# A gated state-space stage re-blocked: four chunks at a time, with a dense state

**Profiler page.** The page is one execution under the profiler, slowest core; times in us unless marked ns, Lnnn a source line. Parts: engine busy times, 40 slices in busy tenths (PEclk is TensorE's granted clock), DMA queues, the critical chain, the costliest instruction groups (busy, mean ns, idle before and its releaser), DMA issues.

```text
span 1877.0 us, 28890 instructions
## 1 busy us (share of the span) xinstructions
PE 1740.0 (93%) x10712; PEld 1419.1 (76%) x10712; DVE 1228.1 (65%) x2039; ACT 752.1 (40%) x1379; POOL 682.6 (36%) x482
## 2 busy tenths in 40 slices
PE   5997999898999999998969969998989999999988
PEld 2886677787777777776948857777877777777778
DVE  4233788654578877887743348885545788878857
ACT  3333454333433333333634334543343333333335
POOL 0353443100035555454414534341001455555534
PEclk9998999999999999999979999999999999999989
DMA  3332010001222222221023320000022222222200
GB/s 110 94 118 112 18 35 1 1 1 63 78 86 94 90 91 91 91 90 34 13 68 99 112 100 17 35 1 1 1 85 70 89 91 93 91 92 91 90 18 24
DMA packets 50014, 120.94 MB, mean 64 GB/s; under 512 B 6082, under 2 KB 10692, under 8 KB 49236
## 3 DMA queue, kind: packets, MB, share of 16 engines
q1 hardware_dynamic: 49876, 119.10, 19.3%
HBM read 116.39 MB, written 2.69 MB: 63 GB/s over the span
## 4 chain that ended last, share of the span: by engine, by line
PE 70%; DVE 10%; POOL 7%; issue 5%; ACT 5%; DMA 2%; SPq 1%; POOLq 0%; DVEq 0%; ACTq 0%
PE ps L531 28%; PE ps L588 6%; PE ps L862 6%; PE ps L612 5%; PE ps L858 5%; PE ps L838 4%; PE ps L800 3%; PE ps L848 3%; POOL silu_g L441 3%; PE ps L567 2%; POOL rb L459 2%; POOL fw_lo L426 2%; PE ps L717 2%; PE ps L718 2%; PE ps L698 2%
## 5 line engine op out<-in xcount | busy, mean ns | idle before, releaser
L417 POOL TENSOR_TENSOR w_in_lo<-w_raw,w_in_hi 128x1024 fp32r<-128x1024 f32 x32 | 76.6, 2394 | 449.1 <-ACT w_in_hi L906 449.1
L531 PE MATMUL ps<-xnT_hi,w_in_hi 128*128 128x512 f32 x512 | 226.9, 443 | 3.9 <-DVEq L320 3.9
L531 PE MATMUL ps<-xnT_hi,w_in_lo 128*128 128x512 f32 x512 | 203.6, 398 | 0.0
L531 PE MATMUL ps<-xnT_lo,w_in_hi 128*128 128x512 f32 x512 | 202.6, 396 | 0.0
L1633 DVE SCALAR_TENSOR_TENSOR ssm_state<-ssm_state,pdec,ps 64x64 f32<-64x64 f32 x448 | 125.2, 279 | 106.1 <-PE ps L848 100.6
L459 POOL TENSOR_TENSOR rb<-ra,rb 128x512 f32<-128x512 f32 x80 | 118.1, 1476 | 200.0 <-DVE rb L1475 199.9
L1596 DVE TENSOR_TENSOR_SCAN lmat<-dec,ident 128x512 f32<-128x512 f32 x128 | 170.6, 1333 | 3.9
L1291 DVE TENSOR_TENSOR hid<-ps,silu_g 128x512 f32<-128x512 f32 (+1 forms) x80 | 55.2, 690 | 171.2 <-POOL silu_g L441 106.5
L493 POOL TENSOR_TENSOR yt<-yg,sz 128x512 f32<-128x512 f32 x64 | 81.7, 1277 | 226.2 <-DVE yg L1642 226.2
L531 PE MATMUL ps<-xnT_hi,fw_hi 128*128 128x512 f32 x312 | 126.9, 407 | 8.6 <-DVE fw_lo L1309 3.9
L1605 DVE TENSOR_TENSOR xw<-x_tok,lmat 128x512 f32<-128x512 f32 x64 | 128.8, 2013 | 6.0 <-issue 0.4
(11 more groups left out here) (188 smaller groups left out, 4600.7 us busy)
## 6 DMA issues: line engine op xcount, KB each, us to landing
dec<-dec_dram SPq DMA_DIRECT2D x64, 512.0 KB, 3.7
w_raw<-in_w_in SPq DMA_DIRECT2D x32, 512.0 KB, 4.4
pdec<-dec_dram SPq DMA_DIRECT2D x128, 128.0 KB, 2.9
fw_raw<-in_fw SPq DMA_DIRECT2D x40, 384.0 KB, 3.1
w_out<-in_w_out SPq DMA_DIRECT2D x3, 2048.0 KB, 8.8
w_raw<-in_w_qkv SPq DMA_DIRECT2D x8, 768.0 KB, 4.3
comb<-comb_dram SPq DMA_DIRECT2D x8, 512.0 KB, 3.6
w_out<-in_w_o SPq DMA_DIRECT2D x2, 2048.0 KB, 10.2
```

The costliest lines, as they stand in the source:

```text
L531: mm = nc.tensor.matmul(out, left(l, k), right(r, k), start=(j == 0), stop=(j == len(steps) - 1))
```

**Timings so far.**

| what | value |
|---|---|
| time, median of 3 runs | 1886.28 us (1884.67 to 1887.5) |
| profiled execution, own time / span | 1878.73 us / 1877.0 us |
| TensorE (PE) busy | 1740.0 us, 93% |
| VectorE (DVE), ScalarE (ACT), GpSimd (POOL) busy | 1228.1 us (65%), 752.1 us (40%), 682.6 us (36%) |
| share of PE in the chain that ended last | 70%; DVE 10%, POOL 7%, issue 5%, ACT 5% |
| L1605 DVE weighting of x, 64 times | 128.8 us, mean 2013 ns |
| L1633 DVE state advance, 448 times | 125.2 us, mean 279 ns |
| L1596 DVE decay scan, 128 times | 170.6 us, mean 1333 ns |
| mean granted TensorE clock | 0.969 of full |

**Reference program.**

```python
# layer 1, mixer: H = 32 heads, P = N = 64, inner width 2048
zxbca = xn @ W_in.T
x_t, z_t, b_t, c_t, a_log = split(zxbca)
decay = exp(-exp(a_log))                       # one number per token and head
def step(states, (xt, bt, ct, dec)):
    states = states * dec + xt[..., None] * bt[..., None, :]
    yt = einsum('bhpn,bhn->bhp', states, ct) + xt * D
y = scan(step) * silu(z_t)
y = (y - mean(y)) * rsqrt(var(y) + eps) * gamma + beta
s = y @ W_out.T
x = x + s * silu(ffn1(xn))
```

**Modification.**

- SSM on TensorE: the per-chunk weave is replaced by blocks. A half-unit now runs: project x and b of the next one, transpose x, all products within chunks, project c, transpose b, all products with carried states, project z, scores, all state updates.
- A state update is two matmuls of 64 columns, one on each half of the array's columns, instead of one of 128 columns, so only the two 64x64 blocks that are used are computed. The state is stored dense as 128x64, with a slot for each of the 7 chunk borders. The product with the state is two 64x64 matmuls on diagonal quarters of the array instead of one of 128x128.
- The decay to the chunk's end is no longer taken out of the decay matrix and multiplied into x in token order (`x_weighted`); a suffix product is made once per batch entry on GpSimd, loaded by DMA, and multiplied into b before its transpose (`b_weighted`). The state advance is one VectorE instruction per chunk in place of two.
- The drains after feed-forward 1 and after the SSM are gone. Single waits stand in their place, and the first steps of the output projection are placed beside the last half-unit.
- The two rows `gamma @ W_out` and `beta @ W_out`, made in the first phase by 16 matmuls and sent through DRAM, are now summed on VectorE in feed-forward 1 of the first entry and spread by a matmul with ones.
- Some buffers shrink to one half-unit, and the ring of split y tiles has 3 slots in place of 4.

```diff
-                def ssm_update(u, m, c):
-                    if c % 4 == 0:
-                        pe.wait_ge(s_btok.sem, s_btok.done(u))
-                        pe.wait_ge(s_xw.sem, s_xw.done(u))
...
-                    nc.tensor.matmul(ps[:, 7, 0:P], b_tok[:, c, :], xw[:, c, :], start=True, stop=True).then_inc(s_up.sem, 1)
+                def unit_updates(u):
+
+                    pe.wait_ge(s_btok.sem, s_btok.done(u))
+                    pe.wait_ge(s_xtok.sem, s_xtok.done(u))
+                    pe.wait_ge(s_st.sem, s_st.done(state_index(u - 1, 3)))
+                    for j in range(4 - u % 2):
+                        for h in range(2):
+                            q = slice(64 * h, 64 * h + 64)
+                            mm = nc.tensor.matmul(ps[q, 7, j * 64:(j + 1) * 64], b_tok[:, j, q], x_tok[:, j, q], start=(j == 0), stop=True,
+                                                  skip_group_check=True)
+                    mm.then_inc(s_up.sem, 1)
+
+                def unit_intra(u):
+
+                    pe.wait_ge(s_xtok.sem, s_xtok.done(u))
+                    pe.wait_ge(s_mt.sem, s_mt.done(2 * u + 1))
+                    pe.wait_ge(s_yg.sem, s_yg.done(u - 1))
+                    for j in range(4):
+                        toks = slice(j * P, (j + 1) * P)
+                        for h in range(2):
+                            q = slice(64 * h, 64 * h + 64)
+                            mm = nc.tensor.matmul(ps[q, 6, toks], x_tok[:, j, q], mt1[:, h, toks], start=(j == 0), stop=(u % 2 == 0 and j == 0),
+                                                  skip_group_check=True)
+                    mm.then_inc(s_i.sem, 1)
+
+                def unit_from_states(u):
+
+                    pe.wait_ge(s_cp.sem, s_cp.done(u))
+                    for j in range(4):
+                        c = 4 * (u % 2) + j
+                        if c == 0:
+                            continue
+                        pe.wait_ge(s_st.sem, s_st.done(state_index(u, j - 1)))
+                        for h in range(2):
+                            q = slice(64 * h, 64 * h + 64)
+                            mm = nc.tensor.matmul(ps[q, 6, j * P:(j + 1) * P], ssm_state[q, c - 1, :], cTp[q, j * P:(j + 1) * P], start=False, stop=True,
+                                                  skip_group_check=True)
+                    mm.then_inc(s_y.sem, 1)
...
                 def ssm_unit(u):
 
                     ahead = u < 2 * HP * (b + 1) - 1
-                    for j in range(4):
...
-                        ssm_update(u, m, c)
-                        ssm_outputs(u, m, c)
-                        if ahead and j == 2:
-                            unit_scores(u + 1)
+                    if ahead:
+                        project_x(u + 1)
+                        project_b(u + 1)
+                        x_turn(u + 1)
+                    unit_intra(u)
+                    if not ahead:
+                        project_z(u)
+                        unit_from_states(u)
+                        return
+                    project_c(u + 1)
+                    b_turn(u + 1)
+                    unit_from_states(u)
+                    project_z(u)
+                    unit_scores(u + 1)
+                    unit_updates(u + 1)
```

VectorE in the SSM phase, the carried state and the weighting:

```diff
+                def b_weighted(u):
+
+                    dve.wait_ge(wdec_in, 32 * (u + 1))
+                    dve.wait_ge(s_b.sem, s_b.done(u))
+                    dve.wait_ge(s_trb.sem, s_trb.done(u - 1))
+                    nc.vector.tensor_tensor(bTw[:], ps[:, 0, :], wdec[:], ALU.mult).then_inc(s_bw.sem, 1)
...
+                def unit_states(u):
+
+                    dve.wait_ge(s_up.sem, s_up.done(u))
+                    dve.wait_ge(s_y.sem, s_y.done(u - 2))
+                    for j in range(4 - u % 2):
+                        c = 4 * (u % 2) + j
+                        if c > 0:
+                            dve.wait_ge(s_st.sem, s_st.done(state_index(u, j - 1)))
+                        made = ps[:, 7, j * 64:(j + 1) * 64]
+                        if c == 0:
+                            ins = nc.vector.tensor_copy(ssm_state[:, 0, :], made)
+                        else:
+                            ins = nc.vector.scalar_tensor_tensor(ssm_state[:, c, :], ssm_state[:, c - 1, :], pdec[:, (c + 1) * P - 1:(c + 1) * P],
+                                                                 made, ALU.mult, ALU.add)
+                        ins.then_inc(s_st.sem, 1)
...
+                    unit_states(u)
+                    if u == 2 * HP * (b + 1) - 1:
+                        return
+                    b_weighted(u + 1)
+                    decay_scan(u + 1, 0)
+                    decay_scan(u + 1, 1)
+                    c_decayed(u + 1)
                     add_skip(u)
+                    decayed_scores(u + 1, 0)
+                    decayed_scores(u + 1, 1)
```

TensorE at the borders of the stage:

```diff
-                end_phase(pe, b, 4)
...
                 u = 2 * b * HP
+                for hf in range(2):
+                    pe.wait_ge(f_hid.sem, f_hid.done(2 * (b * NF + NF - 1) + hf))
                 project_x(u)
+                project_b(u)
                 project_c(u)
                 x_turn(u)
-                project_b(u)
+                b_turn(u)
+                for hf in range(2):
+                    pe.wait_ge(f_sum.sem, f_sum.done(2 * b + hf))
                 unit_scores(u)
-                b_turn(u)
+                unit_updates(u)
                 for u in range(2 * b * HP, 2 * (b + 1) * HP):
                     ssm_unit(u)
-                end_phase(pe, b, 5)
-
                 out_proj1(b)
...
-                    if b == 0 and c == NC // 2:
-                        pe.wait_ge(w_out_in, 16)
-                        for t in range(NT):
-                            mm = nc.tensor.matmul(ps[0:2, 0, 0:DM], gamma_beta[:, t, :], w_out[:, t, :], start=(t == 0), stop=(t == NT - 1))
-                        mm.then_inc(affine_mm, 1)
```

More of the change, by code:

```diff
@@ L51 @@
 XZBC = 4 * P
+YSLOTS = 3
+STATES = NC - 1
+SUFFIX = 8
 SH = 32
@@ L57 @@
 SPLITS = ((0, 0), (0, 1), (1, 0))
-PHASES = 7
+PHASES = 5
 CONSTS = 9
@@ L212, in build @@
         pdec = shared("pdec", [P, T])
+        wdec = shared("wdec", [P, HALF])
         ssm_early_end = nc.sbuf_base
+        bT = shared("bT", [P, HALF])
+        bTw = shared("bTw", [P, HALF])
         w_in.append([shared(f"w_in_{s}1", [P, KT, XZBC], F32R) for s in ("hi", "lo")])
-        bT = shared("bT", [P, HALF])
         cT = shared("cT", [P, HALF])
-        cTp = shared("cTp", [P, T])
-        b_tok = shared("b_tok", [P, NC, P])
+        cTp = shared("cTp", [P, HALF])
+        b_tok = shared("b_tok", [P, 4, P])
         xT = shared("xT", [P, 2, HALF])
[L220 to L223, removed]
+        x_tok = shared("x_tok", [P, 4, P])
+        mt1 = shared("mt1", [P, 2, HALF])
+        ys_start = nc.sbuf_base
+        ys = [shared(f"ys_{s}", [P, YSLOTS, HALF], F32R) for s in ("hi", "lo")]
         y_sum = [shared("y_sum", [P, T]), shared("y_sqsum", [P, T])]
@@ L245, in build @@
         wo = [shared(f"wo_{s}", [P, NT, DM], F32R) for s in ("hi", "lo")]
-        ys = [shared(f"ys_{s}", [P, 4, HALF], F32R) for s in ("hi", "lo")]
         shift = shared("shift", [P, 2, DM])
         sg1 = shared("sg1", [P, 2, DM])
-        assert nc.sbuf_base <= sums_start
+        assert nc.sbuf_base <= ys_start
         done.close()
@@ L357, in _ @@
                     ffn_weights(b, k, a["fw0"][F0[k]])
[L358 to L364, removed]
                     if k == SHARED_TILES:
@@ L397, in _ @@
                         sp.dma_start(dec[:], dec_dram[0, 2 * h:2 * h + 2, toks].partition_broadcast(P)).then_inc(dec_in, 16)
-                        sp.wait_ge(s_st.sem, s_st.done(4 * (u - 2) + 3))
+                        sp.wait_ge(s_bw.sem, s_bw.done(u - 1))
+                        for k in range(2):
+                            sp.dma_start(wdec[64 * k:64 * k + 64, :],
+                                         dec_dram[2, 2 * h + k:2 * h + k + 1, toks].broadcast_to([64, HALF])).then_inc(wdec_in, 16)
+                        sp.wait_ge(s_st.sem, s_st.done(STATES * (n - 1) + (3, STATES - 1)[hf]))
                         for k in range(2):
@@ L481, in _, with decay_suffix @@
                 end_phase(pool, b, 3)
+                def decay_suffix():
+                    w = dec_w[:].rearrange("p (c t) -> p c t", t=P)
+                    pool.wait_ge(s_dec.sem, s_dec.done(b))
+                    nc.gpsimd.memset(w[:, :, P - 1:P], 1.0)
+                    nc.gpsimd.tensor_copy(w[:, :, 0:P - 1], dec_t[:].rearrange("p (c t) -> p c t", t=P)[:, :, 1:P]).then_inc(suffix_step, 1)
+                    for k in range(SUFFIX - 1):
+                        reach = 1 << k
+                        pool.wait_ge(suffix_step, SUFFIX * b + k + 1)
+                        nc.gpsimd.tensor_tensor(w[:, :, 0:P - reach], w[:, :, 0:P - reach], w[:, :, reach:P], ALU.mult).then_inc(suffix_step, 1)
+                decay_suffix()
```

(98 more changed lines are left out.)

166 lines of the change are left out of this document (60 added, 106 removed).

**Forecast.** TensorE was taken to bound the SSM stage; 54 us there, 38 at its borders and 10 at the start sum to 102 us, less 5 kept back for new waits, giving 1789 us, between 1767 and 1818 us.

**After the run.** Change in run time: -3.2%.

| | before | after |
|---|---|---|
| time, median of 4 runs | 1885.47 us (1882.74 to 1887.5) | 1824.47 us (1821.39 to 1828.0) |
| ratio, 95% interval | | 0.9678 [0.9655, 0.9701] |
| span of the profiled execution | 1877.0 us | 1825.9 us |
| busy: PE, DVE, ACT, POOL | 1740.0, 1228.1, 752.1, 682.6 us | 1678.8, 1082.6, 757.6, 665.3 us |
| mean granted TensorE clock | 0.969 | 0.962 |

One execution of a later run, 2712.11 us with a clock of 0.557 from end to end, is left out wherever that run is compared.

A forecast was written before the change was run, and what follows sets the result against it.

The forecast's parts named there:

- That TensorE bounds the stage and VectorE's savings buy only slack: SSM stage: TensorE fills a half-unit of about 11.5 us without a gap; VectorE has slack, so its savings gain no time.
- The stage, 54 us: SSM stage: cheaper updates and products in blocks take 0.85 us less per half-unit, 54 us over 64.
- the products at 3.0 us a half-unit: SSM blocks per half-unit: updates 0.7, products within chunks 1.2, products with states 1.1 us, 3.0 in all.
- The start, 10 us: First phase: the 9.11 us of affine matmuls, with a wait for their weights, leave the chain; about 10 us go.
- The borders, 38 us: SSM entry and exit without drains: about 8 us less on entry and 11 on exit, 38 us over two entries.
- The 5 us kept back "for new waits": Allowance of 5 us for the suffix product on GpSimd, affine sums in feed-forward 1 and three y slots.

**Why the prediction was wrong, and where it was right.**

The kernel went from 1885.5 to 1824.5 us. The main cause is TensorE's stream in the SSM stage: two half-units take 21.28 us where they took 23.30, 64 us over the kernel, and in the steady part neither chain of waits has a wait in it. Most of that remains when the smaller updates are taken back, and the order of the work decides it. With the same matmuls put back between projection parts, nothing else changed, the kernel took 1904.75 us, 80 us more than the changed kernel and more than the kernel before. With only the state update put back on the whole array, still in its block, it took 1834.54 us, 10 to 15 us more; so the halved columns are the smaller part. What the quarter-array product with the state is worth by itself was not run; in blocks it costs 0.255 us a pair, and a whole-array product of the same 128 columns 0.27. One product with a state of zeros in every eight is no longer made.

The prediction was 1789 us, 1767 to 1818, from three sums: 54 us from the SSM stage, 38 us from its borders, 10 us at the start of the kernel, less 5 kept back for new waits.

- That TensorE bounds the stage and VectorE's savings buy only slack: right. VectorE lost 145.5 us of busy time in all, and the chain after is TensorE alone in the steady part of the stage.
- The stage, 54 us: right in direction and low, 64 us measured. The half-unit before was 11.65 us and not about 11.5, a slip of subtraction that the sum does not use. It priced the products at 3.0 us a half-unit, and they take 2.49, one product with a state fewer in two half-units among the reasons; it left out that the projection matmuls behind a block of small products take longer (1.60 us for six, 1.39 before in three of four), which gives 0.43 us back for each half-unit.
- The start, 10 us: right, 10.1 us measured, once the affine matmuls are out of the first phase.
- The borders, 38 us: this is the step that failed. The stretch from feed-forward 1 to the third half-unit became longer by 16.5 and 9.6 us, where 8 less were expected for each entry, and the exit gave 3.3 and 5.2 us where 11 were expected for each. Together they cost about 18 us where they should have brought 38.
- The 5 us kept back "for new waits" named the suffix product and sized it wrongly. It takes GpSimd 14.56 us at the start of feed-forward 1, and there VectorE's subtractions with two SBUF inputs take 2.06 and 2.34 us instead of 0.75 and 0.69. TensorE stands still for 4 us and its clock falls to 0.50 (1.2 GHz of 2.4). With these products cut to one column, in a kernel that took 1811.41 us with them, the time was 1795.71 us, 15 us less.

The Trainium skill, "SBUF — State Buffer", section "Who interferes with whom", says that a VectorE instruction with two SBUF inputs contends with a GpSimd instruction that reads SBUF. By that rule the trace agrees: the subtraction from two SBUF tiles went from 0.69 to 2.34 us beside GpSimd, and VectorE's product of PSUM with one SBUF tile stayed at 0.68 us beside the same work. I had looked at each engine's own load in that stage, where GpSimd was idle, and took idle for free.

The second thing overlooked at the entry is the order of the DMA queue. The change lets each half-unit's new small load wait for the weighting of b, and the second pair's 512 KB of weights stand in the same queue behind it. They were issued at 1419.57 us, landed 5.2 us later, and ScalarE, in its fixed order, held the copy of x behind them; TensorE stood still from 1424 to 1428 us and went on at a clock of 0.50. With this one load issued before the wait, the kernel took 1811.41 us, 10.5 us less by the ratios and 13 us by the plain medians.

Both together gave 1795.71 us, 26 us below the changed kernel by the ratios and 29 us by the plain medians. The borders fell 56 us short of their forecast (18 us lost for 38 gained), of which the stage's 10 us on top of its own forecast hid a part. In the traces these two causes are 30 us of the 56: the stretch from feed-forward 1 to the third half-unit went from 98.8 and 91.4 us to 82.2 and 77.8. Even so it is only 0.1 and 4 us shorter than in the kernel before, where 8 were expected; those 12 us were not explained. The exit is the remaining 13.5 us. Cutting the affine sums as well changed nothing that the runs could measure (1796.49 us).

The exit is only partly explained. The drain (all engines waiting for each other at the end of a phase) is gone, but the first tiles still reach TensorE one by one, with pauses of 1.0 to 1.5 us. Moving ScalarE's wait on GpSimd away changed nothing (1824.95 us): VectorE, stretched from 0.74 to 1.77 us beside GpSimd's last sums, became the next to hold it. That the stretch is what bounds the exit is argued from the trace and was not tried, and the ring of three y tiles was not tested, so the cause at the exit stays open.

On the main cause: a change of mode is here a step between matmuls on the whole array, on column halves, on row halves and on quarters. The Trainium skill, "TensorEngine Tiling (Array Packing)", section "Key Properties", says that changing the tiling mode drains TensorE, while changing the tile does not. The runs agree with it. Counting changes of mode in the program, a half-unit has 10 in the kernel before, 7 in the changed one and 15 on average with the blocks taken apart, where 8 more cost 1.32 us, about 0.165 us each. With the updates on the whole array, still in their block, it has 6. By that figure, as an estimate, the 4 fewer changes of that kernel are 0.66 of the 1.01 us gained for each half-unit, and the product with zeros, at 0.27 us for two half-units, is about 0.13. The halved updates, less the one change of mode that they bring, are the measured 0.23. By the same figures, again an estimate, the quarter-array products bring two changes, 0.33 us, and save 0.015 us a pair; whether one whole-array product in the same block would be faster was not run.

**What to carry to other kernels.**

Group small matmuls of one array shape into blocks; count the changes of shape in TensorE's order, and charge each to the matmuls behind it as well as to itself. Before work is put on an idle engine, look at what its neighbour does in those microseconds: here 14.56 us on GpSimd cost the kernel 7 to 8 us each time, and VectorE's work beside it was stretched. When a drain is removed, follow each in-order queue across the border: a load that waits for a new event holds everything behind it.

**What was not expected of the hardware.**

- Three projection matmuls of 512 columns take 0.70 us behind others of their kind, and 0.90 us behind a product on part of the array; the cost of a change of shape falls mostly on the large matmuls.
- A GpSimd instruction on only 32 partitions stretches VectorE's work on 128 partitions by 3.4 times (0.69 to 2.34 us), where VectorE reads two SBUF tiles.
- GpSimd itself got faster without VectorE's weighting of x: its sums in the steady part of the SSM phase went from means of 1876 and 1643 ns to 1276 and 1285 ns. That the weighting was what held them was not tested by a run of its own.
